# PSUM operands, an overlapped projection, early loads and a reordered attention turn in a chain of four graph layers

### Which function is being tuned?

```python
h = relu(layernorm(x)); x = x + L0(h)   # three times: relu(concat(h, mean of h[src] by dst) @ W + b)
h = relu(layernorm(x)); x = x + L1(h)   # layer norm, graph attention with 4 heads of 32, feed-forward
h = relu(layernorm(x)); x = x + L2(h)   # relu(h[src] + edge_attr) summed by dst, MLP with batch norms
h = relu(layernorm(x)); x = x + L3(h)   # h[src] + edge_attr summed by dst
# attention: a = leaky_relu(a_src[src] + a_dst[dst]); p = exp(a - max by dst)
#            out = sum by dst of p * xh[src], divided by sum by dst of p
```

### What does the change do?

In the aggregation passes the window (and in the attention pass the window and the messages' factors) is kept in PSUM instead of SBUF, so that each large VectorE operation has one PSUM operand. The edge pass (agg4) becomes a function of its own, with the one-hot as the stationary matrix. In the attention pass the one-hot's transposes by TensorE and their copies by ScalarE are replaced by a load of the destinations, broadcast over partitions, and a comparison. `Project` runs the second layer norm of the chunk before while the first of the next is under way. Loads stand earlier, or are split so that work begins after the first four chunks. Besides, TensorE takes both halves' sums at the head of the next attention turn.

```diff
@@ aggregate (edge branches removed)
-    bank_of = lambda h, q, k: net.psum[0:high[k], (h * SG + q) % NB * 512 + k * W:...]
+    bank_of = lambda h, q, k: net.psum[0:high[k], h * 512 + (k * SG + q) * W:...]
+    window = net.psum[:, 2 * 512:2 * 512 + W]
...
-                            pe.wait_ge(added, n * 2 * GPH + h * SG + q + 1 + 2 * GPH - NB)   # per group
+                        pe.wait_ge(added, n * 2 * GPH + h * SG + SG)                         # per half
...
-                        net.window[:, :].unsqueeze(1).broadcast_to([P, ST, W]),
+                        window.unsqueeze(1).broadcast_to([P, ST, W]),
                         ALU.is_equal).then_inc(onehot_ready[h], 1)
...
-                        dve.wait_ge(summed[h], n * SG + SG + q + 1)
+                        dve.wait_ge(summed[h], n * SG + 2 * SG)
@@ edge_pass (new), TensorE
+                        for q in range(GPH):
+                            for t in range(q * GT, (q + 1) * GT):
+                                m = T.matmul(bank(h)[0:W, q * 2 * D:(q + 1) * 2 * D].rearrange("p (a f) -> p a f", a=2),
+                                             onehot[h][:, t, :], both[k][h][:, :, t * D:(t + 1) * D], ...)
+                        m.then_inc(packed[h], 1)
+                        pe.wait_ge(copied[h], n + 2)          # ScalarE: PSUM -> staged[h]
+                        pe.wait_ge(added[h], n + 1)
+                        for x in range(2 * GPH):
+                            t = T.transpose(bank(2 + h)[:, x * W:(x + 1) * W], staged[h][:, x * D:(x + 1) * D],
+                                            net.ident[0:W, 0:W])
@@ edge_pass (new), VectorE, one turn
+                        dve.wait_ge(gathered[h], n * 256 + 256)
+                        dve.wait_ge(attr_loaded[h], n * 32 + 32)
+                        V.tensor_tensor(msgs[k][h], rows[h], attr[h], ALU.add).then_inc(message[h], 1)
+                        if not first:
+                            add(dve.snap(i - 1), dve.snap(n - 1), 1 - k, h)
+                        ... compare of the other half, window in PSUM
@@ gat_pass, SyncE
+                    sp.wait_ge(own_ready, n + 1)
+                    for a in range(2):
+                        sp.dma_start(flipped[a * W4:(a + 1) * W4, :].rearrange("p (h f) -> p h f", h=2),
+                                     net.RELROW[bass.ds(half, 2), a, :].unsqueeze(0)
+                                     .broadcast_to([W4, 2, HALF // 2 * TILE])).then_inc(rel_loaded, 16)
@@ gat_pass, ScalarE
-                    for f in range(4):
-                        act.wait_ge(flips, n * 4 + f + 1)
-                        S.copy(flipped[:, f * 512:(f + 1) * 512], bank(2 + f % 2)).then_inc(flips_copied, 1)
+                    S.activation(factors, u[:, 0:P], ACT.Exp)          # factors: PSUM
@@ gat_pass, TensorE
-                    for f in range(4):
-                        pe.wait_ge(flips_copied, n * 4 + f + 1)
-                        for q in range(4):
-                            t = T.transpose(bank(2 + f % 2)[:, q * P:(q + 1) * P], onehot_flat[k][...], net.ident[:, :])
-                        t.then_inc(flips, 1)
                     if not first:
                         sums_of(pe.snap(n - 1), (s + 2) % 3, 1 - k, 0)
+                        sums_of(pe.snap(n - 1), (s + 2) % 3, 1 - k, 1)
...
                     T.matmul(bank(1)[:, 257:258], den_select, alpha, ...).then_inc(alpha_spread, 1)
                     if not first:
-                        sums_of(pe.snap(n - 1), (s + 2) % 3, 1 - k, 1)
                         lift(pe.snap(n - 1), 1)
@@ gat_pass, VectorE and GpSimd
+            for k in range(2):
+                stage_index(net, k, k).then_inc(index_ready, 1)        # now ahead of the memsets
+                    dve.wait_ge(rel_loaded, n * 32 + 32)
+                    V.tensor_scalar(flipped, flipped, lane, None, ALU.is_equal).then_inc(flipped_ready, 1)
-                        V.tensor_tensor(by_head, by_head, x[:, :, D:D + H].unsqueeze(3)...
+                        V.tensor_tensor(by_head, by_head, heads4(factors)[:, h * HALF:(h + 1) * HALF].unsqueeze(3)...
-                pool.wait_ge(cleared, r + 1)
@@ normalise (gat_output and gin_output alike, with HT)
-                sp.dma_start(A[:, 0:N], net.XT).then_inc(s["loaded"], 16)
+                sp.dma_start(A[:, 0:LEAD * CH], net.XT[:, 0:LEAD * CH]).then_inc(s["loaded"], 16)     # LEAD = 4
+                sp.dma_start(A[:, LEAD * CH:N], net.XT[:, LEAD * CH:N]).then_inc(s["rest"], 16)
@@ prepare: the load of x for the first normalise is issued here, with a wait at the stage's end
@@ Project.tensor (ScalarE, VectorE, SyncE in the same order)
+        self.mean_second(pe, c)
         pe.wait_ge(self.average, c + 1)
         T.matmul(dense(net, 0), self.ws[:, 0:D], B, start=True, stop=False)
         T.matmul(dense(net, 0), self.ws[:, D:2 * D], A, start=False, stop=True).then_inc(self.product, 1)
+        self.var_second(pe, c)
+        pe.wait_ge(self.x, c + 1)
+        T.matmul(dense(net, 0), net.mean_w[:, :], B, start=True, stop=True).then_inc(self.mean1, 1)
+        self.rows_second(pe, c)
+        pe.wait_ge(self.squared1, c + 1)
+        T.matmul(dense(net, 0), net.mean_w[:, :], A, start=True, stop=True).then_inc(self.var1, 1)
```

More of the change, by code:

```diff
@@ L691, in aggregate @@
     A, Cc = net.A, net.C
-    edges = extra == "edges"
-    width = D
     S = 2
     ST, SG = 2 * HALF // S, 2 * GPH // S
-    rows = [net.work[:, h * ST * XW:h * ST * XW + ST * width] for h in range(S)]
-    rows3 = [r.rearrange("p (t f) -> p t f", f=width) for r in rows]
-    attr = [net.B[:, h * HALF * D:(h + 1) * HALF * D] for h in range(2)]
+    rows = [net.work[:, h * ST * XW:h * ST * XW + ST * D] for h in range(S)]
+    rows3 = [r.rearrange("p (t f) -> p t f", f=D) for r in rows]
     piles = [net.C[:, REG + h * SG * W:REG + (h + 1) * SG * W] for h in range(S)]
     onehot = net.onehot[:, :, :, :].rearrange("p a t w -> p (a t) w")
[L704 to L708, removed]
+    ahead = 1
     staged = NIT - 1 + ahead
@@ new lines, in _ @@
+        @block.tensor
+        def _(pe):
+            for h in range(S):
+                pe.sem_inc(summed[h], SG)
+            if dense:
+                follow.tensor_begin(pe)
+            R = pe.value_load(net.rounds[0:1, 0:1], min_val=1, max_val=256)
+            with pe.Fori(0, R) as r:
+                with pe.Fori(0, NIT) as i:
+                    n = pe.snap(r * NIT + i)
+                    for h in range(S):
+                        pe.wait_ge(piled[h], n + 1)
+                        pe.wait_ge(gathered[h], n * 16 * ST + 16 * ST)
+                        pe.wait_ge(added, n * 2 * GPH + h * SG + SG)
+                        for q in range(SG):
+                            for k in range(GT):
+                                t = q * GT + k
+                                last = nc.tensor.matmul(bank_of(h, q, 0),
+                                                        rows3[h][:, t, :], onehot[:, h * ST + t, :],
+                                                        start=(k == 0), stop=(k == GT - 1))
+                            if extra:
+                                last = nc.tensor.matmul(bank_of(h, q, 1), net.ones[:, :],
+                                                        piles[h][:, q * W:(q + 1) * W], start=True, stop=True)
+                            last.then_inc(summed[h], 1)
+                    if dense:
+                        with pe.If(i < NIT - 1):
+                            due_chunks(net, pe, i, i + 1, lambda c: follow.tensor(pe, c))
+            if dense:
+                due_chunks(net, pe, NIT - 1, None, lambda c: follow.tensor(pe, c))
+                follow.tensor_end(pe)
@@ new lines, in edge_pass, with each, _, gather @@
+def edge_pass(net, table):
+    nc = net.nc
+    A, B, Cc, V = net.A, net.B, net.C, net.nc.vector
+    WIDE = HALF * D
+    rows = [net.work[:, h * HALF * XW:h * HALF * XW + WIDE] for h in range(2)]
+    attr = [B[:, (2 + h) * WIDE:(3 + h) * WIDE] for h in range(2)]
+    msgs = [[B[:, (4 * k + h) * WIDE:(4 * k + h + 1) * WIDE] for h in range(2)] for k in range(2)]
+    both = [[B[:, (2 * k + h) * WIDE:(2 * k + h + 3) * WIDE].rearrange("p (k r) -> p k r", k=3)[:, ::2, :]
+             for h in range(2)] for k in range(2)]
+    onehot = [net.onehot[:, h, :, :] for h in range(2)]
+    staged = [net.wtmp[0:W, h * 512:(h + 1) * 512] for h in range(2)]
+    bank = lambda k: net.psum[:, k * 512:(k + 1) * 512]
+    window = bank(4)[:, 0:W]
+    sem = lambda k: net.sem(f"ep_{k}")
+    two = lambda k: [net.sem(f"ep_{k}{h}") for h in range(2)]
+    gathered = [net.pool_sem() for _ in range(2)]
+    sources = sem("sources")
+    lists, cleared, index_ready, moved = sem("lists"), sem("cleared"), sem("index"), sem("moved")
+    attr_loaded, message, relued, onehot_ready = two("attr"), two("message"), two("relued"), two("onehot")
+    packed, copied, turned, added = two("packed"), two("copied"), two("turned"), two("added")
```

(136 more changed lines are left out.)

460 lines of the change are left out of this document (267 added, 193 removed).

### What does the profiler show before the change?

One profiled execution on the slowest core, in us unless ns is written; L12 is line 12 of the kernel. 1 busy time (PEld: TensorE's weight loads), 2 busy tenths in 40 slices (PEclk: granted clock), 3 DMA queues, 4 the chain that ended last, 5 costly groups with the idle time before them and its releaser, 6 DMA issues. The chain is left out here.

```text
span 15740.7 us, 109679 instructions
## 1 busy us (share of the span) xinstructions
PE 6751.7 (43%) x30570; PEld 5750.5 (37%) x30571; DVE 3363.2 (21%) x6077; ACT 1060.8 (7%) x2079; POOL 9456.6 (60%) x9490
## 2 busy tenths in 40 slices
PE   3334333333333444443444444665555656333333
PEld 2333333333332223232333333435555654233333
DVE  4222222000001111121333333341111114110111
ACT  1000000000000000000111111140000002000000
POOL 2666666666666666665555555306666661566666
PEclk8555555555555555555656655575555557555555
DMA  2111111111111111121111111122222222211111
GB/s 90 47 47 48 47 48 45 48 48 47 48 48 48 57 56 58 57 60 51 39 44 44 44 44 44 42 89 82 81 84 84 86 81 80 67 53 53 53 55 52
DMA packets 502638, 904.96 MB, mean 57 GB/s; under 512 B 171985, under 2 KB 324470, under 8 KB 500896
## 3 DMA queue, kind: packets, MB, share of 16 engines
q0 software_dynamic: 301056, 623.59, 14.2%
q1 hardware_dynamic: 201412, 279.27, 5.3%
HBM read 795.34 MB, written 106.87 MB: 57 GB/s over the span
## 5 line engine op out<-in xcount | busy, mean ns | idle before, releaser
L761 POOL DMA_INDIRECT work<-rows_a,index x4704 | 4669.6, 993 | 2321.8 <-issue 1536.3
L823 PE MATMUL psum<-onehot,work 128*128 128x80 f32 x12544 | 2713.0, 412 | 4533.2 <-DMA work<-rows_a,index 3193.2
L823 PEld LDWEIGHTS psum<-onehot,work 128*128 128x128 f32 x12544 | 2623.3, 321 | 4636.6 <-issue 4634.6
L761 POOL DMA_INDIRECT work<-rows_b,index x3136 | 3171.0, 1011 | 1654.2 <-issue 1066.2
L1276 POOL DMA_INDIRECT regionC<-attention_rows,index x1568 | 1569.8, 1001 | 1215.2 <-PE psum L1373 661.3
L905 DVE TENSOR_TENSOR regionA<-regionA,psum 128x80 f32 x980 | 230.2, 235 | 5304.5 <-remote 3762.4
L823 PE MATMUL psum<-onehot,regionB 128*128 128x80 f32 x3136 | 747.2, 412 | 653.8 <-issue 459.6
L823 PEld LDWEIGHTS psum<-onehot,regionB 128*128 128x128 f32 x3136 | 714.8, 328 | 682.6 <-issue 667.7
L834 PE MATMUL psum<-onehot,regionB 128*128 128x80 f32 x3136 | 741.5, 410 | 479.3 <-issue 478.9
L834 PEld LDWEIGHTS psum<-onehot,regionB 128*128 128x128 f32 x3136 | 715.1, 328 | 480.5 <-issue 480.1
L871 DVE TENSOR_TENSOR onehot<-rel_n,window 128x1280 f32<-128x1280 f32 x490 | 730.8, 1492 | 185.2 <-issue 180.7
(11 more groups left out here) (327 smaller groups left out, 6441.0 us busy)
## 6 DMA issues: line engine op xcount, KB each, us to landing
regionB<-in_edge_attr SPq DMA_DIRECT2D x195, 512.0 KB
work<-rows_a,index POOLq DMA_INDIRECT x4704
work<-rows_b,index POOLq DMA_INDIRECT x3136
regionC<-attention_rows,index POOLq DMA_INDIRECT x1568
x_transposed<-regionA SPq DMA_DIRECT2D x75, 250.0 KB, 6.3
rows_a<-regionC SPq DMA_DIRECT2D x50, 250.0 KB
h_transposed<-regionB SPq DMA_DIRECT2D x50, 250.0 KB, 5.2
regionB<-h_transposed SPq DMA_DIRECT2D x2, 6250.0 KB, 25.1
```

The lines of the kernel that those rows point to most:

```text
L761: pool.indirect_dma_start(rows3[h][:, t, :], None, table, bass.IndirectOffsetOnAxis(ap=net.index[:, k, h * ST + t:h * ST + t + 1], axis=0) ...
L823: last = nc.tensor.matmul(bank_of(h, q, 0), msgs3[h][:, t, 0:D], onehot[:, h * ST + t, :], start=(k == 0), stop=(k == GT - 1))
```

### How long did it take before?

| what | value |
|---|---|
| time, median of 3 runs (lowest to highest) | 15728.06 us (15693.3 to 15733.81) |
| the profiled execution, own time / span | 15742.48 us / 15740.7 us |
| busy: TensorE, its weight loads, VectorE, ScalarE, GpSimd | 43%, 37%, 21%, 7%, 60% |
| gathers issued, in all | 9,408 |
| GpSimd on the four passes without edge data, with `rows_a` (3) and `rows_b` (1 of 2) | `rows_a`: 4704 gathers, 4669.6 us busy, 2321.8 us idle before them |
| GpSimd on the attention pass | 1568 gathers, 1569.8 us busy, 1215.2 us idle before them |
| gathers run in agg5 | from about 13450 to 15720 us |
| gathers run in the attention pass | from about 7370 to 10075 us |
| gathers run in agg4 (edge data) | from about 10605 to 13070 us |
| granted TensorE clock, mean | 0.55 of full speed |

### What was expected?

Gathers were taken to set the time, with TensorE's chain longer in the attention pass. Savings of 200 (windows), 300 (attention), 220 (edge), 175 (starts) and 40 (projection) sum to 935 us: about 14,790 us, range 14,350 to 15,200.

### What happened to the run time?

The edit saved 2.7% of the run time.

The changed kernel takes 15296.72 us (median of 8 runs, 15282.34 to 15330.92) against 15725.02 us for the kernel before on the same chip: a ratio of 0.9732, 95% interval 0.9721 to 0.9744, so 428 us faster. The profiled execution has a span of 15304.8 us against 15740.7 us.

A forecast was written before the change was run, and what follows sets the result against it.

The forecast's parts named there:

- PSUM windows: In the four passes without edge data, windows in PSUM stop comparisons delaying gathers: about 1 us a turn, 200 us in all.
- The stretched TensorE block stays.: In agg5, TensorE's 7.1 us of work for one half, stretched to 23 us, was expected to remain so.
- Attention pass: 16 transposes, four copies and part of TensorE's gaps go, the slot frees earlier: 56 to about 50 us a turn, 300 us.
- Edge pass: In agg4, half as many summing matmuls and a second message buffer: 50 to about 45.5 us a turn, 220 us.
- Stage starts: Idle or buffer-clearing starts shrink: 40 us first norm, 35 attention pass, about 25 at each of four later loads; 175 us.
- The projection: The changed projection was expected to give 40 us.
- The way to slower: Attention sums ahead of VectorE's chain and the 1 MB broadcast delay gathers, edge pass gains nothing: near 15,950 us; slower: 0.03.

### Why was the prediction wrong?

It forecast 14,790 us, 935 us less; the change brought 428. The direction was right, the sum was over twice too large. The main cause of what was gained is the attention pass, 2694.6 to 2507.0 us, and in it the order of TensorE's sums (both halves' at the head of the next turn) together with the broadcast load of the destinations that replaced the transposes: with only the order put back the kernel took 15555 instead of 15297 us.

What is missing, 500 us, lies in four places: 166 us in the edge pass (agg4), 117 in the four plain aggregation passes (240 forecast with the projection, 123 measured), 112 in the attention pass and 102 at the stage starts. The step that failed in the passes was to price a turn by the work taken off TensorE or GpSimd, and to take TensorE's late results as given. In their place the runs showed that a turn grows with the gathers that GpSimd issues. In the edge and attention passes the length of GpSimd's unbroken rows of gathers counts: with a pause after each 16 gathers the edge pass took 2326.1 instead of 2411.4 us and the attention pass 2395.1 instead of 2507.0, with no work taken off. In the plain passes the pause helped nothing, and a turn took about 1.44 us for each gather, also with less work for TensorE: with 24 gathers instead of 32 a turn of agg1 took 34.7 instead of 46.2 us, and with 8 tiles summed instead of 32 it stayed at 46.0. Why a gather costs the other engines this time is open.

- **PSUM windows, 200 us over four passes: about 60 there, nothing in the whole.** It was read rightly that a comparison of two SBUF operands lengthens the gathers: the excess over 0.94 us fell from 70 to 87 us a pass to 8 to 17. It was wrong to subtract that from the turn. With the windows put back in SBUF the first three plain passes took 24, 15 and 25 us more and agg5 took 4 less, though each had 55 to 74 us of longer gathers again, and the kernel took 15295.9 us, the same. The attention pass had 137 us of longer gathers and took 2 us more. In the turn that the prediction itself had read, GpSimd waited 5.8 us for TensorE's late result, and most of what a shorter gather saves only makes that wait longer. The Trainium skill's page "SBUF — State Buffer", section "Who interferes with whom", says that a VectorE instruction with two SBUF inputs contends with a GpSimd instruction that reads SBUF, and one with at most one SBUF input, outside some fast modes, does not; the trace agrees (a gather of 1.88 us beside such a comparison, 0.94 us beside one with a PSUM operand).
- **"The stretched TensorE block stays."** True, 23 us before and after. But it was taken as a piece of TensorE's chain, beside which other savings count. With a quarter of the sums the turn hardly moved, so it is not TensorE's work that fills it.
- **Attention pass, 56 to 50 us a turn, 300 us.** It went from 55.3 to 51.4 us, 188 us in the pass. The 2,740 us from which the 56 were worked out were 2694.6 in the trace. The terms named were the transposes and the earlier free slot. Both are real, but neither stands alone: the new order without the broadcast gave 26 us, the broadcast with the old order made the pass 65 us longer than before, and both gave 188. With the broadcast TensorE's stretch of one matmul in some 2 us ended about 45 us after the first of 32 gathers, in either order; what the order changes is what TensorE still owes GpSimd after that, 11.6 or 6.0 us.
- **Edge pass, 50 to 45.5 us a turn, 220 us: the largest miss.** It went from 50.5 to 49.4 us, 54 us in the pass. In the new pass a turn of about 43 us alternates with one of about 56, as it did before the change. The timeline after shows the long one:

```profile
11348.96 0.95 POOL L909 DMA_INDIRECT work<-rows_b,index  x1 [15.07 <-DVE regionB L1044]
...
11368.14 8.79 PE L981 MATMUL psum<-regionB,onehot 128*80 128x256 f32 x32 [1.41 <-ACT regionB L958]
...
11387.72 0.58 ACT L961 COPY weights<-psum 80x512 f32<-80x512 f32 x1 [19.72 <-remote]
```

  The summing block that started at 11368.14 ends at 11376.9; ScalarE's copy of the result starts at 11387.72, 11 us later. GpSimd mostly runs through 64 to 80 gathers in a row and then stands 11 to 16 us until the others have caught up. With a pause after each 16 gathers the copy came at most 2.7 us after the block, and the pass was 85 us shorter. So the halved matmuls were work that did not set the time in those turns; no run separates them from the second buffer, so what each gave of the 54 us is not shown.
- **Stage starts, 175 us.** They gave 73 us: -4 at the first norm instead of 40 (the load of x went in front of the lists that `prepare` needs, and the idle stretch now begins at 74 us instead of 132), 21 at the attention pass instead of 35, and 22 and 34 over the two stretches that hold the four later loads, instead of 100. The 34 are uncertain: the stretch before agg5 took 348.7 us here, and 309.2 to 337.6 in other traces with the same code there. The time to the first gather lay between 302.3 and 312.0 us in the traces with the new start, so the -4 are nothing.
- **The projection, 40 us.** About right: with the windows in SBUF, agg2 took 2292.2 us against 2335.9 before, 44 less. No run has the projection alone, and agg0, which has none, was 12 us shorter in the same comparison.
- **The way to slower,** that the sums at the head delay the chain VectorE waits for, did not come: they were the best part. Its 15,950 us do not follow from its own terms: a turn 20 us longer than the 50 hoped for, with no gain in the edge pass, makes 15,990 us, and one 20 us longer than the 56 of before 16,290.

### What carries over to other kernels?

A stall that is taken off an engine is worth little if that engine waits for another in the same turn; add its wait and its stall before and after, and see whether the sum moves. Where several changes leave the length of a turn as it was, count what the turn holds and change that count alone: here the number of gathers moved it, and neither GpSimd's durations nor TensorE's work did. And when one engine must catch up before another is released, put what releases it first, as the attention's sums were.

### What did the runs show of the hardware?

- A long unbroken row of gathers makes the other engines late. In the edge pass of the changed kernel TensorE's result was taken mostly 0.1 to 2.2 us after the modelled end of its last matmul while GpSimd had issued up to 11 gathers without a break, 0.2 to 20 us after it with 16 to 20, and 21 to 55 us after it with 30 or more (part of this last figure is time in which the engine that uses the result waited for something else too). With a pause after each 16 gathers it was never more than 2.7 us. The matmuls' own records look undisturbed in the plain passes (32 in 7.1 us, the result used 16.6 us after them). What shows it is the waits of others, VectorE's register instructions of 0.7 us, and in the attention pass one matmul in 1.4 to 2.8 us.
- In the plain passes a turn takes 1.44 us for each gather. What is occupied for that time is open: GpSimd issues one in 1.25 us, and the data of half of them had landed 2.1 us after the issue, in agg5 those of all within 3.7 us, so the transfers themselves do not fall behind. Whether the bytes, the descriptors or the semaphore updates count was not tried, nor whether the recording of the trace takes part. It is also open why a pause helps the edge and attention passes and not these.
- The Trainium skill's page "SBUF — State Buffer", section "Who interferes with whom", says that a DMA never contends with a compute engine. This case is not so free of interference: with the gathers of each turn broken in two by a pause, and nothing else changed, the attention pass was 112 us shorter. Whether any SBUF port has part in it, which is what the section is about, no run shows.
